# VectorE reads two PSUM banks with one instruction in an attention kernel, and the output weights and first output tile are prepared at other places

## What was changed

VectorE reads both banks of a red slot with one instruction, where the pair doesn't wrap around the ring and the slot has under four pieces. `red_out` becomes one semaphore, which TensorE counts up once per slot, after the last matmul of both banks; `red_done` counts slots and not banks. The normalisation takes both banks at once, too. The output weights are read from DRAM at `left == 2` instead of `left == 1`, and VectorE makes both their high and their low part. In the last step, slot 2 (`TILE_SLOT`) turns and splits the first tile of the output projection, in memory of `kT[2]` and `qT[2]`; GpSimd gathers its rows at the start of that step and those of the second tile at its end.

```diff
 def has_slot(left, r):
-    return r == TURN_R or slot_at(r)[0] <= left or left == LAST and r in WO_SLOTS
+    return r == TURN_R or slot_at(r)[0] <= left or left == LAST and r in (*WO_SLOTS, TILE_SLOT)
+TILE_SLOT = 2
...
+        aT_hi, aT_lo = ([t[:, i, :].rearrange("p (c x) -> p c x", x=P)[:, 0:DC, :] for i in range(2)] for t in (kT[2], qT[2]))
...  (sync)
-                    if left == 1:
+                    if left == 2:
                         sp.dma_start(wo_raw[:, :, :], w_out.rearrange("(t p) d -> p t d", p=P)).then_inc(wo_in, 16)
...  (gpsimd)
+                    if left == LAST:
+                        pool.wait_ge(red_done, red_base(n, left))
+                        stage(pool, 0, 0, 0)
...
                     if left == LAST:
-                        pool.wait_ge(red_done, 2 * red_base(n, left) + count(left, "red"))
-                        stage(pool, 0, 0, 0)
+                        stage(pool, 1, 0, 1)
...  (scalar)
-                act.wait_ge(red_out[x], red_base(n, left) + r + 1)
-                act.activation(wo_hi[:, 2 * r + x, :], ring[(RED_AT[r] + x) % RING], ACT.Copy).then_inc(wo_hi_done, 1)
+                        if left == LAST and TILE_SLOT in (*SPREAD[2 * u], *SPREAD[2 * u + 1]):
+                            act.wait_ge(red_out, red_base(n, left) + TILE_SLOT + 1)
+                            act.activation(aT_hi[0], ring[RED_AT[TILE_SLOT] % RING].rearrange("p (c t) -> p c t", c=DC), ACT.Copy)\
+                               .then_inc(a_hi, 1)
...  (tensor)
-                        pe.wait_ge(red_done, 2 * red_base(before, of) + count(of, "red", back) + 1)
+                        pe.wait_ge(red_done, red_base(before, of) + count(of, "red", back) // 2 + 1)
...
-                            if x == n - 1 and (several or not diag):
-                                mm.then_inc(red_out[g], 1)
...
-                                if j == 1:
-                                    mm.then_inc(red_out[g], 1)
+                    mm.then_inc(red_out, 1)
...
+                def turn_first_tile(n, left, r):
+                    pe.wait_ge(staged, 1)
+                    for x in range(2):
+                        bank_free(n, left, RED_AT[r] + x)
+                    for c in range(DC):
+                        mm = pe.transpose(ring[RED_AT[r] % RING][:, c * P:(c + 1) * P], at[0][:, c * P:(c + 1) * P], ident[:, :])
+                    mm.then_inc(red_out, 1)
...  (vector)
-                def maxima(slot, banks, pieces):
+                def maxima(slot, at, pieces):
                     p, qb, kc = pieces[0]
                     w, n, e = piece_cols(qb, kc), len(pieces), SB * kc + qb - 4 * kc
-                    for g in range(2):
-                        v.wait_ge(red_out[g], slot + 1)
-                        src = banks[g][:, 0:n * w]
+                    pair = at % RING + 1 < RING and n < 4
+                    v.wait_ge(red_out, slot + 1)
+                    for g in [slice(0, 2)] if pair else [slice(g, g + 1) for g in range(2)]:
+                        src = psum[:, (at + g.start) % RING:(at + g.start) % RING + g.stop - g.start, 0:n * w]
                         if n == 1:
-                            dst = top[:, g, p, e:e + 1]
+                            dst = top[:, g, p, e]
...
-                        v.tensor_reduce(dst, src, AX.X, ALU.max).then_inc(red_done, 1)
+                        ins = v.tensor_reduce(dst, src, AX.X, ALU.max)
+                    ins.then_inc(red_done, 1)
...
+                def normalise(n, slot, at):
+                    v.wait_ge(red_out, slot + 1)
+                    o = psum[:, at % RING:at % RING + 2, :].rearrange("p c (b h x) -> p (c b) h x", b=4, h=QH)
+                    v.reciprocal(inv[:, :, :], o[:, :, :, HD]).then_inc(inv_done, 1)
+                    v.wait_ge(inv_done, n + 1)
+                    dst = attn[:, bass.ds(n, 1), :, :].rearrange("p a b (h d) -> p (a b) h d", h=QH)
+                    v.tensor_tensor(dst, o[:, :, :, 0:HD], inv[:, :, :].unsqueeze(3).broadcast_to([P, SB, QH, HD]),
+                                    ALU.mult).then_inc(red_done, 1)
...
                         elif left == LAST:
+                            v.wait_ge(red_out, slot + 1)
+                            for x in range(2):
+                                dc = 2 * r + x
+                                v.tensor_scalar(wo_hi[:, dc, :], ring[(RED_AT[r] + x) % RING], 1.0, None, ALU.mult).then_inc(wo_hi_done, 1)
                             for x in range(2):
                                 dc = 2 * r + x
                                 v.wait_ge(wo_hi_done, dc + 1)
-                                v.tensor_tensor(wo_lo[:, dc, :], banks[x], wo_hi[:, dc, :].bitcast(F32), ALU.subtract).then_inc(red_done, 1)
+                                ins = v.tensor_tensor(wo_lo[:, dc, :], ring[(RED_AT[r] + x) % RING], wo_hi[:, dc, :].bitcast(F32), ALU.subtract)
+                            ins.then_inc(red_done, 1)
...  (output projection: gpsimd, and the first turn_tile(0, 0) and cut(0, 0) of each engine are gone)
-                    if left:
+                    if left >= 2:
                         pool.wait_ge(a_turned, n + A0)
-                        stage(pool, n + 1, i + (t + 1) // TB, (t + 1) % TB)
+                        stage(pool, n + 2, i + (t + 2) // TB, (t + 2) % TB)
-                turn_tile(0, 0)
-                cut(0, 0)
```

More of the change, by code:

```diff
@@ L237, in pairs_before @@
     return sum(unit_pairs(x) for x in range(u) if has_unit(left, x))
+assert RED_AT[TURN_R] % RING + 1 < RING
 assert count(BUFS, "exp") == FULL_E == count(2, "exp") and count(2, "red") == 2 * NRED
@@ L287, in build @@
         wo_lo = qT[1][:, :, :].rearrange("p a (b d) -> p (a b) d", d=D)
-        attend_stage(nc, sem, bank, turner, quad_in, qT, kT, v_all, ident, mask_q, mask_k, attn, w_out, wo_hi, wo_lo, stage)
-        combine_stage(nc, sem, bank, x_in, wo_hi, wo_lo, z_all, at, staged, stage, ident, out)
+        aT_hi, aT_lo = ([t[:, i, :].rearrange("p (c x) -> p c x", x=P)[:, 0:DC, :] for i in range(2)] for t in (kT[2], qT[2]))
+        a_hi, a_lo = sem("a_hi"), sem("a_lo")
+        attend_stage(nc, sem, psum, bank, turner, quad_in, qT, kT, v_all, ident, mask_q, mask_k, attn, w_out, wo_hi, wo_lo, stage, staged, at, aT_hi, aT_lo, a_hi, a_lo)
+        combine_stage(nc, sem, bank, x_in, wo_hi, wo_lo, z_all, at, staged, stage, aT_hi, aT_lo, a_hi, a_lo, ident, out)
 class Turner:
@@ L809, in _, with attend_stage @@
                 groups(v, body)
-def attend_stage(nc, sem, bank, turner, quad_in, qT, kT, v_all, ident, mask_q, mask_k, attn, w_out, wo_hi, wo_lo, stage):
+def attend_stage(nc, sem, psum, bank, turner, quad_in, qT, kT, v_all, ident, mask_q, mask_k, attn, w_out, wo_hi, wo_lo, stage, staged, at, aT_hi, aT_lo, a_hi, a_lo):
     with ExitStack() as ctx:
@@ L830, in attend_stage @@
         v_copied = sem("v_copied")
-        red_out = [sem(f"red_out{g}") for g in range(2)]
+        red_out = sem("red_out")
         red_done = sem("red_done")
@@ L994, in step @@
                             for j in range(np):
-                                if j == 1:
-                                    take_weights(n, left, SPREAD[2 * u])
                                 for g in range(2):
@@ L1004, in step @@
                                                        ACT.Exp).then_inc(exp_done, 1)
-                            take_weights(n, left, SPREAD[2 * u + 1] if np == 2 else [*SPREAD[2 * u], *SPREAD[2 * u + 1]])
+                        if left == LAST and TILE_SLOT in (*SPREAD[2 * u], *SPREAD[2 * u + 1]):
+                            act.wait_ge(red_out, red_base(n, left) + TILE_SLOT + 1)
+                            act.activation(aT_hi[0], ring[RED_AT[TILE_SLOT] % RING].rearrange("p (c t) -> p c t", c=DC), ACT.Copy)\
+                               .then_inc(a_hi, 1)
                         if u == U_TAKE0 and left < FIRST:
@@ L1036, in bank_free @@
                             else:
-                                pe.wait_ge(red_done, uses[-1] + 1)
+                                pe.wait_ge(red_done, uses[-1] // 2 + 1)
                         if at % RING == HRING:
@@ L1124, in turn_output @@
                         if left == FIRST:
-                            pe.transpose(ring[at % RING][:, 0:P], ident[:, :], ident[:, :]).then_inc(red_out[c], 1)
+                            mm = pe.transpose(ring[at % RING][:, 0:P], ident[:, :], ident[:, :])
                             continue
@@ L1130, in turn_output @@
                             mm = pe.transpose(ring[at % RING][:, b * P:(b + 1) * P], oT[c][:, b * P:(b + 1) * P], ident[:, :])
-                        mm.then_inc(red_out[c], 1)
+                    mm.then_inc(red_out, 1)
                 def turn_out_weights(n, left, r):
@@ L1140, in turn_out_weights @@
                             mm = pe.transpose(ring[at % RING][:, t * P:(t + 1) * P], wo_raw[:, t, dc * P:(dc + 1) * P], ident[:, :])
-                        mm.then_inc(red_out[x], 1)
```

(77 more changed lines are left out.)

## What the kernel has to compute

```python
xn = layernorm(x)                                   # x: (2, 1024, 512)
q, k, v = split(clip(xn @ w_qkv.T, -8, 8))
q, k = layer_norm(q, q_ln_w, q_ln_b), layer_norm(k, k_ln_w, k_ln_b)
scores = einsum('bqhd,bkhd->bhqk', q, k) * 16 ** -0.5 + slope[h] * (pos_k - pos_q)
probs = softmax(where(causal, scores, -inf))
attn = einsum('bhqk,bkhd->bqhd', probs, v)          # 32 heads of 16
s = attn @ w_out.T
g = silu(xn @ W.T + bias + lora(xn))
out = x + s * g
```

## Baseline

| | |
|---|---|
| time, median of 3 runs | 769.41 us (768.26 to 791.15) |
| the profiled execution's own time | 765.16 us |
| its span in the profile | 763.4 us |
| busy: TensorE / VectorE / ScalarE / GpSimd | 719.7 / 569.2 / 429.4 / 153.2 us |
| maxima (L1212) | 608 instructions, 360.7 us busy |
| exponentials (L1001, L1003) | 640 instructions, 312.3 us busy |
| granted TensorE clock, mean | 0.961 |

### One profiled run, no edit

The page is one execution under the profiler, slowest core; times in us unless marked ns, Lnnn a source line. Parts: engine busy times, 40 slices in busy tenths (PEclk is TensorE's granted clock), DMA queues, the critical chain, the costliest instruction groups (busy, mean ns, idle before and its releaser), DMA issues. The chain is left out here.

```text
span 763.4 us, 16804 instructions
## 1 busy us (share of the span) xinstructions
PE 719.7 (94%) x5263; PEld 446.5 (58%) x5263; DVE 569.2 (75%) x1085; ACT 429.4 (56%) x906; POOL 153.2 (20%) x247
## 2 busy tenths in 40 slices
PE   3799999999996699999999999999999999977997
PEld 3688888888883355454455555445454544432886
DVE  1666566666658678998999899899989989930565
ACT  3203333334234167777787787778778777766432
POOL 4001212222225012112122212211221221111120
PEclk8799999999997589999999999999999999999899
DMA  9502324232285762463266236326524622010344
GB/s 304 192 14 83 119 90 127 86 131 81 96 158 146 124 101 48 56 96 73 32 87 87 46 56 94 61 35 94 80 43 67 96 58 39 3 57 17 111 163 150
DMA packets 43804, 68.70 MB, mean 90 GB/s; under 512 B 10060, under 2 KB 27676, under 8 KB 43716
## 3 DMA queue, kind: packets, MB, share of 16 engines
q1 hardware_dynamic: 43700, 65.05, 40.1%
q0 software_dynamic: 64, 3.15, 1.0%
HBM read 44.90 MB, written 24.12 MB: 90 GB/s over the span
## 5 line engine op out<-in xcount | busy, mean ns | idle before, releaser
L1212 DVE TENSOR_REDUCE top<-psum 128x1 f32<-128x512 f32 (+3 forms) x608 | 360.7, 656 | 31.5 <-PE psum L1059 14.3
L1001 ACT ACTIVATE prob<-psum 128x512 f32<-128x512 f32 (+1 forms) x512 | 256.0, 583 | 98.7 <-PE psum L1094 98.3
L1111 PE MATMUL psum<-prob,vq 128*32 128x512 f32 (+3 forms) x1536 | 165.2, 502 | 1.9 <-POOL prob L951 1.5
L1094 PE MATMUL psum<-qT,kT 63*128 63x512 f32 (+3 forms) x768 | 156.0, 405 | 5.4 <-DMA qT<-mrow 3.9
L1073 PE MATMUL psum<-kT,qT 60*128 60x512 f32 (+3 forms) x768 | 156.5, 415 | 4.3 <-DVE top L1212 3.5
L1094 PEld LDWEIGHTS psum<-qT,kT 63*128 63x128 f32 x768 | 80.8, 188 | 129.4 <-DVE top L1212 61.6
L951 POOL TENSOR_SCALAR_AFFINE_SELECT prob<-prob 128x512 f32<-128x512 f32 x128 | 81.2, 634 | 365.1 <-ACT prob L1001 247.8
L1073 PEld LDWEIGHTS psum<-kT,qT 60*128 60x128 f32 x768 | 82.6, 193 | 35.8 <-DVE top L1212 10.4
L1059 PE MATMUL psum<-mask_k,mask_q 64*128 64x128 bf16 (+1 forms) x704 | 77.2, 274 | 3.1 <-DVE top L1212 1.9
L337 POOL TENSOR_TENSOR part<-full,part 128x512 fp32r<-128x512 f32 x32 | 41.2, 1289 | 191.1 <-ACT part L333 191.0
L665 PE MATMUL psum<-wt_hi,xT_hi 128*128 128x512 f32 x256 | 73.1, 407 | 1.2 <-DVE wt_lo L748 1.2
(11 more groups left out here) (92 smaller groups left out, 575.6 us busy)
## 6 DMA issues: line engine op xcount, KB each, us to landing
kT<-k_scratch SPq DMA_DIRECT2D x96, 128.0 KB
qT<-q_scratch SPq DMA_DIRECT2D x96, 128.0 KB
q_scratch<-part SPq DMA_DIRECT2D x32, 256.0 KB, 2.2
k_scratch<-part SPq DMA_DIRECT2D x32, 256.0 KB, 2.2
xt<-_attn_hidden_states_dram SPq DMA_DIRECT2D x16, 256.0 KB, 2.7
xc<-_attn_hidden_states_dram SPq DMA_DIRECT2D x16, 256.0 KB, 2.8
out_dram<-y SPq DMA_DIRECT2D x16, 256.0 KB, 2.0
z_all<-in_L_attn_w_qkv_dram SPq DMA_DIRECT2D x2, 1024.0 KB, 6.5
```

What stands on the lines that cost most here:

```text
L1001: act.activation(prob[u % NPROB][:, 2 * j + g, 0:w], src[:, 0:w], ACT.Exp).then_inc(exp_done, 1)
L1094: mm = pe.matmul(ring[(at + g) % RING][:, k * w:(k + 1) * w], kT[s][rows, p, kb * P:(kb + 1) * P], qT[s][rows, p, q0:q0 + w], start=True, ...
L1111: mm = pe.matmul(out_t[32 * h:32 * h + 32, q0 - CW * c:q0 - CW * c + w], vq[s][:, kb, h, :], prob[u % NPROB][:, h, 0:w], start=(u == first ...
L1212: v.tensor_reduce(dst, src, AX.X, ALU.max).then_inc(red_done, 1)
```

## On the chip

The kernel now needs 1.2% more time.

The changed kernel takes 778.67 us (median of 4 runs, 778.05 to 780.65). Against runs of the kernel before on the same chip the ratio is 1.0122, with a 95% interval of 1.0089 to 1.0155: slower by 1.2%. The profiled execution took 778.59 us, its span is 776.8 us. The medians lie 9.3 us apart (769.41 and 778.67 us) and the two spans 13.4 us (763.4 and 776.8 us), since the profiled execution of the kernel before was 4 us faster than its median; what follows explains the 13.4 us.

The account below looks back on a forecast made before the run. The prediction took VectorE to limit the attention steps where the change acts, with TensorE having some slack. From 769.4 us it subtracted 12 us for the steps and 4 us for the end, giving 753.5 us, range 742 to 766 us.

Parts of the forecast that it names:

- VectorE's fixed cost: Attention steps: pairing 15 maxima slots and the normalisation saves 16 fixed costs of 0.095 us, 1.5 us per step.
- VectorE alone set the pace: Attention steps: the condition under which the saved instruction costs would count in full, some 23 us over 15 steps.
- the idle time: Attention steps: VectorE's waiting was expected to grow by half of what the paired reads save.
- 12 us remain: Attention steps: the gain left from some 23 us after VectorE's added waiting takes half of the saving.
- the later release: Maxima slots: a slot's first bank comes free only with its second, about 0.6 us later; next users often straddle two slots.
- the way to the other side: Attention steps: VectorE waits 0.2 us at ten slots of 15 steps, 30 us against 27 saved, ending at 773 us.
- The end: Last step and output projection: earlier output weights, fewer ScalarE copies and an earlier first tile save together about 4 us.

## Looking back

### Why the prediction was wrong

The forecast was 753.5 us, 2% faster; the kernel became 1.2% slower.

**The main cause.** One instruction over two banks ties the two banks together on both sides: it can start only when both are written, and TensorE gets both back only when it ends. Seven banks shared by exponent pairs and maxima slots had just been enough to keep VectorE fed: it was busy for 24.65 of 26.9 us per attention step. With each bank still read by itself and only TensorE's wait put at the end of the slot, the step grew from 26.88 to 28.83 us (the kernel's ratio was 1.025, 1.014 to 1.036); with only VectorE's start put behind both banks it grew to 27.53 us; with both to 30.02 us. The paired instructions give 1.69 us of that 3.14 us back, and 28.33 us are left, 1.44 us more than before, in each of 13 measured steps: 18.8 us. With the waits for both banks kept only at the 15 slots that one instruction really reads as a pair, the step was still 28.37 us, so it is the pairs that cost.

**Right in part: VectorE's fixed cost could be saved, and the saving counts.** With one instruction per bank and both waits, the step was 30.02 us, and pairing brought it to 28.33 us. That VectorE alone set the pace in the kernel before, as the forecast took it, no run shows: TensorE's busy time, of which the ends are modelled, filled the whole step there (26.93 of 26.93 us). The saving was forecast as 16 x 0.095 = 1.5 us of busy time per step (15 pairs and the normalisation); the traces show 24.65 - 23.45 = 1.2 us, of which 0.9 us are the 15 pairs, 0.06 us each. On this the Trainium skill's page "Perfetto Trace Analysis", section "Optimizing Scalar/DVE Operations", says that VectorE pays about 125 ns per instruction on PSUM, and that grouping can improve throughput when the engine is saturated. The runs show less: about 95 ns per instruction where reads follow each other without a gap (a pitch of 628 ns less 512 columns of 1.04 ns), and 60 ns saved per pair.

**Wrong: the step of the sum that failed is the idle time.** The forecast named the later release (0.6 us, and next users that straddle two slots) and then had VectorE's idle time grow by half of what was saved, some 0.75 us per step, "12 us remain". It grew by 2.6 us per step (2.3 to 4.9 us), more than twice the 1.2 us saved. The half was a guess, behind which no measured number stood. The kernel and its trace could have warned: a slot's first bank comes free some 0.6 us later, of 17 of the 20 slots the two banks go to two different users seven places on, and VectorE's idle time before was only 2.3 us in 26.9. That these three add up to the loss is an argument; measured is that the later release alone, with no instruction of VectorE changed, took its idle time from 2.3 to 4.2 us.

**Named but underweighted: the way to the other side.** The strongest way to a slower kernel was put as the coarser release making VectorE wait at every second slot, 0.2 us at ten slots, which ends at 773 us. That was the larger part of the mechanism, and it was forecast at 2.0 us per step where the idle time grew by 2.6 us; the saving set against it was too large (1.5 us instead of 1.2 us). In the changed kernel VectorE waited at 8 of its maxima slots per step, 0.45 us each (2.4 us in 4 waits and 1.2 us in 4), where in the kernel before it waited at 3 banks, 1.0 us together. VectorE's waits of one step (us in total, times, longest), first in the kernel before, 516.66 to 543.58 us, then in the changed one, 529.37 to 557.69 us:

```profile
DVE top L1212 <- PE psum L1059: 0.7, 2, 0.5
DVE inv L1232 <- PE psum L1130: 0.4, 1, 0.4
DVE top L1212 <- PE psum L1073: 0.3, 1, 0.3
```

```profile
DVE top L1224 <- PE psum L1062: 2.4, 4, 0.7
...
DVE top L1224 <- PE psum L1076: 1.2, 4, 0.5
DVE inv L1244 <- PE psum L1130: 1.0, 1, 1.0
```

**The late start was left out.** The forecast spoke of the release only, not of VectorE's wait until both banks are written. Alone, this late start costs 0.65 us per step; together with the release, the two cost 0.5 us more than their sum. The normalisation shows it best: before, VectorE took the first bank while TensorE turned the second, and waited 0.39 us; with the late start alone it waited 0.79 us, in the changed kernel 0.99 us.

**The end: direction right.** Forecast were 4 us less, by earlier output weights and an earlier first tile of the output projection. The traces before and after show 2.8 us less in the last step (the wait of 2.67 us for the output weights is gone) and 2.85 us less from the reciprocal of the last normalisation to the first matmul of the output projection. Another 2.2 us there are luck, which the forecast hadn't counted: the first projection ran at a higher granted clock in the execution traced after. The kernel with only this part of the change had a ratio of 0.996 (0.990 to 1.002) to the kernel before, about 3 us in the medians; so the gain is seen in the traces but isn't clear of the scatter in the times. In the changed kernel it hides a part of the loss.

The same section of the Trainium skill's page "Perfetto Trace Analysis" has a second rule: where VectorE isn't saturated but causes bubbles on other engines, "breaking up instructions may allow work to be completed sooner". Here VectorE was busy for 92% of the step, and what that rule describes is measured all the same: by bank the step takes 26.9 us, by pairs 28.3 us.

### What to carry to other kernels

An instruction that reads two buffers saves one fixed cost, here 0.06 us, and in exchange the producer gets the first buffer back a whole read (0.6 us) later and the consumer starts later. Compare these two before merging reads in a ring of few buffers. A ring of odd length, where the next user straddles two pairs, should be the worse case, but no run here had another ring. To find out cheaply, leave the instructions alone and only coarsen the waits: if that costs clearly more than merging can save (here 3.14 us a step against 1.2 us), merging loses. And measure such loops from step to step; here the gain at the end hid part of a loss of 1.44 us in every step.

### What the runs showed of the hardware

Reading two PSUM banks in one instruction runs at the same rate as reading one: 682 ns for 512 columns, 954 ns for 768 and 1220 ns for 1024 over two banks, about 1.05 ns per column with a fixed part near 145 ns. And TensorE's granted clock after a gap isn't the same in every execution: with gaps of 1.9 us before the output projection, the twelve matmuls of the first projection took 5.20 us at 0.54 of the full clock in one and 3.03 us at the full clock in another. The length of that gap doesn't decide it: after gaps of 1.5 us they took 4.58 us at 0.63 in one run and 3.02 us at the full clock in another, after gaps of 2.2 us 4.58 us at 0.63 and 3.00 us at the full clock. What does decide it, no run shows.
